# Mixer: three of GpSimd's four softplus subtractions moved into the scan loop, the exponential table loaded behind the last logarithm

## What was changed

GpSimd's loop over four subtractions becomes a function. The first stays where it was. The other three are issued in the scan loop, each behind the product of step n = 3 of the q before, and the wait for all four goes. `finish_delta(q)` now waits for its own subtraction. On ACT a small exponential of a [128, 16] tile, whose result nobody reads, stands behind the last logarithm.

```diff
-            for q in range(B * DT):
+            def small_term(q):
 
                 pool.wait_ge(s_("sp_ln"), q + 1)
                 pool.wait_ge(s_("sp_c"), q + 1)
                 g.tensor_tensor(sp_l[:, q, :], sp_l[:, q, :], du[:, q, :], ALU.subtract).then_inc(s_("sp_small"), 1)
-            pool.wait_ge(s_("sp_small"), B * DT)
+
+            small_term(0)
             pool.wait_ge(s_("bc_ready"), B)
 
             def finish_delta(q):
+                pool.wait_ge(s_("sp_small"), q + 1)
                 g.tensor_tensor(delta[:, q, :], delta[:, q, :], sp_l[:, q, :], ALU.add).then_inc(s_("later_terms"), 1)
...
                 g.tensor_tensor(dBu[:, k % HRING, :], du[:, q, :], Bs[:, k % HRING, :], ALU.mult)\
                     .then_inc(s_("dBu_ready"), 1)
+                if q + 1 < B * DT and n == 3:
+                    small_term(q + 1)
                 if q + 1 < B * DT and n == 5:
                     finish_delta(q + 1)
...
                 sc.activation(sp_l[:, q, :], sp_w[:, q, :], ACT.Ln).then_inc(s_("sp_ln"), 1)
             act.wait_ge(s_("rate_step"), 3)
+            sc.activation(rt[:, 5, :], rt[:, 0, :], ACT.Exp)
             act.wait_ge(s_("sp_relu"), B * DT)
```

## What the kernel has to compute

```python
delta = softplus(delta_r @ W_dt + b_dt)           # [B, L, 256]
A = -exp(A_log)                                    # [256, 16]
deltaA = exp(delta[..., None] * A)
dBu = delta[..., None] * Bm[:, :, None, :] * u[..., None]
# scan over time: h = dA_t * h + dBu_t ; y_t = sum_n h[:, :, n] * C_t[n]
y = ys + u * D
y = y * silu(res)
return y @ W_out
```

## The kernel as it stood

| | us |
|---|---|
| median of three runs | 974.49 |
| the profiled execution | 975.71 |
| its span | 974.1 |
| DVE busy in the span | 747.9 (77%) |
| PE busy | 747.0 (77%) |
| ACT busy | 471.0 (48%) |
| POOL busy | 398.5 (41%) |
| DVE scans, L1277, 64 times | 145.9 |
| DVE weighings, L1283, 64 times | 76.5 |
| POOL products, L701, 64 times | 150.2 |

### One profiled run, no edit

How to read it: one execution, slowest core, us unless ns; L and a number is a source line. 1 busy time by engine, 2 the same in 40 slices (tenths; PEclk the granted TensorE clock), 3 DMA queues, 4 the chain that set the end, 5 groups by cost and what they waited for, 6 DMA issues and landing times.

```text
span 974.1 us, 12148 instructions
## 1 busy us (share of the span) xinstructions
PE 747.0 (77%) x3564; PEld 302.6 (31%) x3564; DVE 747.9 (77%) x1187; ACT 471.0 (48%) x549; POOL 398.5 (41%) x511
## 2 busy tenths in 40 slices
PE   5369999999999999969569971953657667668682
PEld 3212222222222222345447860411222222224211
DVE  3589999999999999555012116788999999998658
ACT  2237777777777777714113222783332323231452
POOL 3526633223322332006705452029977777570000
PEclk9669999999999999967879995955999989899796
DMA  4652122112111113120114313023543434420122
GB/s 124 211 196 55 53 55 54 50 54 54 54 51 52 56 51 87 37 63 28 52 50 139 103 58 92 3 90 129 191 155 130 166 121 166 150 88 0 44 70 60
DMA packets 57430, 83.77 MB, mean 86 GB/s; under 512 B 16211, under 2 KB 35078, under 8 KB 57382
## 3 DMA queue, kind: packets, MB, share of 16 engines
q1 hardware_dynamic: 44450, 66.19, 22.2%
q0 software_dynamic: 9472, 11.09, 3.9%
q10 hardware_dynamic: 3460, 5.89, 1.7%
HBM read 63.58 MB, written 16.16 MB: 82 GB/s over the span
## 4 chain that ended last, share of the span: by engine, by line
PE 39%; DVE 36%; issue 13%; DMA 4%; POOL 4%; ACT 3%; SPq 1%; DVEq 0%; ACTq 0%; POOLq 0%
DVE arena L1024 12%; PE pair L1431 10%; DVE arena L1283 7%; PE pair L1419 7%; PE pair L1510 7%; DVE arena L1277 5%; PE pair L1600 4%; PE pair L1611 4%; POOL slot_x_d L639 3%; DVE xnum L283 1%; DVE ln_stats L271 1%; PE pair L1660 1%; DVE arena L1342 1%; DVE xT L1343 1%; DMA arena<-xT 1%
## 5 line engine op out<-in xcount | busy, mean ns | idle before, releaser
L1024 DVE TENSOR_REDUCE arena<-pair 128x1 f32<-128x512 f32 x512 | 327.3, 686 | 20.6 <-PE pair L1421 16.2
L749 ACT ACTIVATE arena<-pair 128x1024 f32<-128x1024 f32 x256 | 248.1, 1021 | 94.5 <-PE pair L1431 94.5
L701 POOL TENSOR_TENSOR arena<-arena 128x1024 f32<-128x1024 f32 x64 | 150.2, 2355 | 50.7 <-DVE arena L1277 49.3
L1277 DVE TENSOR_TENSOR_SCAN arena<-pair,arena 128x1024 f32<-128x1024 f32 x64 | 145.9, 2281 | 2.7 <-POOL arena L701 2.7
L903 ACT ACTIVATE pair<-arena,alog 128x1024 f32<-128x1024 f32 x64 | 71.5, 1118 | 149.1 <-DVE arena L1277 149.1
L1510 PE MATMUL pair<-arena 128*32 128x512 f32 x1024 | 136.7, 606 | 0.6 <-ACT arena L749 0.6
L1718 PE MATMUL pair<-arena,ident 128*128 128x512 f32 x256 | 128.2, 625 | 11.7 <-DVE arena L1289 11.7
L1431 PE MATMUL pair<-arena 99*128 99x512 bf16 x512 | 134.8, 386 | 0.1
L1419 PE MATMUL pair<-arena 64*128 64x512 bf16 x256 | 102.8, 402 | 30.6 <-DVE arena L1024 22.7
L1421 PE MATMUL pair<-arena 64*128 64x512 bf16 x256 | 102.9, 402 | 0.0
L1709 PE MATMUL pair<-arena,sel 96*128 96x512 bf16 x128 | 40.7, 401 | 77.6 <-DVE arena L1283 72.2
(11 more groups left out here) (259 smaller groups left out, 938.9 us busy)
## 6 DMA issues: line engine op xcount, KB each, us to landing
arena<-b_rows_d SPq DMA_DIRECT2D x64, 512.0 KB, 3.7
arena<-in_L_ffn_w SPq DMA_DIRECT2D x16, 256.0 KB, 2.9
arena<-q_parts_d SPq DMA_DIRECT2D x32, 96.0 KB
arena<-q_parts_d POOLq DMA_DIRECT2D x32, 96.0 KB, 2.4
arena<-k_parts_d SPq DMA_DIRECT2D x32, 96.0 KB
arena<-xT SPq DMA_DIRECT2D x12, 256.0 KB
slot_x_d<-zero ACTq DMA_DIRECT2D x4, 645.0 KB, 8.5
arena<-slot_x_d SPq DMA_DIRECT2D x8, 322.5 KB, 4.1
```

Of the source, the lines that this page charges most:

```text
L701: g.tensor_tensor(dBu[:, k % HRING, :], du[:, q, :], Bs[:, k % HRING, :], ALU.mult)\
L749: sc.activation(probs[:, kt % NPROB, :], st_pair[kt % 2][:, :], ACT.Exp, scale=SCALE)\
L1024: v.reduce_max(mx[:, mslot, n // 2, n % 2:n % 2 + 1], ring_bank[item % 3], AX).then_inc(s_("ring_read"), 1)
L1277: v.tensor_tensor_scan(hh[:, k % HRING, :], dA_pair[k % 2][:, :], dBu[:, k % HRING, :], 0.0, ALU.mult, ALU.add)\
```

## Timing with the edit

Change in run time: -0.59%.

The changed kernel took 969.48 us (median of five runs, 967.76 to 969.85) against 974.49 for the kernel before (five runs, 973.16 to 975.55). The medians are 5.0 us apart. The ratio over all the runs is 0.9941, which is 5.7 us, with a 95% interval of 0.993 to 0.9953, or 4.6 to 6.8 us. Run again beside other kernels it took 968.96 us against 974.98, ratio 0.9936 (0.9923 to 0.995); 5.0 to 5.6 us were expected there and the medians are 6.0 apart.

What follows compares the result with a forecast made beforehand. DVE and GpSimd taking turns bound the front, DVE the loop. Front -6.17 and L1292 +0.6 gave -5.6 us, taking the median from 974.49 to 968.9 us (chance 0.80); range 967.2 to 971.8.

Steps and rivals of the forecast that it cites:

- The parts that the range names: Beyond the forecast, the range allowed 1.3 us of PE clock waits won or lost and 0.8 us of spread between runs.
- Three subtractions leave the front: Ahead of the first scan: L1250, L1267 and L1269 run without GpSimd beside them, so that scan starts 6.17 us earlier.
- The three excesses: Extra durations of L1250, L1267 and L1269 beside GpSimd's subtractions before the first scan: 2.02 + 2.12 + 2.02 us.
- ACT's table load: Before the first scan: ACT finishes earlier than GpSimd's first product with or without the edit, so it is worth 0.
- The moved subtractions hide: In the scan loop: GpSimd's slack covers them, 0.75 us to spare at scan 4 and 0.48 at scan 6.
- L1292: DVE's instruction closing a q: GpSimd's product beside it shifts 0.3 us later at q = 1 and 2, +0.6 us.
- PE's clock: PE's low clock around the loop: clock waits of 1.3 us won or lost, in the range but not the sum.
- R1: Loop: the first moved subtraction misses its 0.48 us of slack and costs 2.3 us; time 971.2 us, chance 0.10.
- R2: Loop: GpSimd's work always holds DVE, all three subtractions cost 2.3 us each; time 975.8 us, chance 0.04.
- R3: Loop start: PE stays at 1.2 GHz and holds DVE, slower; 981.9 us if for the whole first q, chance 0.03.
- R4: Before the loop: something else releases the first scan, so the front doesn't shorten; time 974.5 us, chance 0.03.

## Looking back

### Why the prediction was right

968.9 was forecast, with a range of 967.2 to 971.8; 969.48 and 968.96 were measured. The cause and the main term are as forecast. That the number came within 0.6 us is in part luck: the front gave 6.04 us instead of 6.17 and the loop took 0.17 instead of 0.6, which partly cancel, and the profile's 5.9 us came out as medians 5.0 and 6.0 us apart in two comparisons. The parts that the range names, 1.3 and 0.8 us, would reach down to 966.8 and not 967.2. Point by point:

- *Three subtractions leave the front, -6.17.* Measured -6.04. The three excesses were right (2.02 + 2.13 + 2.03). L1252 took 2.85 instead of 2.61 us because the remaining subtraction began 0.04 us ahead of it and not 0.29 (+0.24), and GpSimd's product started 0.14 us behind L1274 and not 0.22 (-0.08). The steps with two and three subtractions at the front show the cause as well as the size.
- *ACT's table load, 0.* Right: with and without it the profile has the same 6.22 us, and ACT's edit alone moved nothing. The margin without it was 1.4 us, as worked out. Its small exponential took 0.22 us.
- *The moved subtractions hide, by 0.75 and 0.48 us.* No wait of DVE's between the first scan and the first close appears. By the same count (product's end plus 0.12) the margins were 0.69 us at scan 4 (671.11) and 0.40 at scan 6 (677.74). The place behind n = 0, with no margin, paid 2.28 us; what decides is GpSimd's lead.
- *L1292, +0.3 twice.* Measured +0.31 and +0.30 (2.85 and 2.84 against 2.54).
- *PE's clock, a small gain or loss.* The prediction named it for the range and put nothing for it in the sum. It was a gain of 0.34 us at the third close (0.98 against 1.32 us of waiting), and so the loop took +0.17 where +0.6 was forecast (0.61 - 0.34 leaves 0.27; the other 0.1 is spread over the turns). This gain isn't tied to the change by any run: with the same loop order the wait was 0.98, 0.97, 1.12, 0.80 and 1.32 us in five profiles. PE's granted clock also rose sooner after the loop began: C's row for n = 2 took 0.86 us (see the rows below) against 1.06 in the earlier trace rows.

```profile
664.63 1.03 PE L1714 MATMUL pair<-arena,sel 96*128 96x512 bf16 x2 [13.60 <-DVE arena L1288]
665.46 3.62 PE L1723 MATMUL pair<-arena,ident 128*128 128x512 f32 x4
668.87 0.86 PE L1714 MATMUL pair<-arena,sel 96*128 96x512 bf16 x2
669.57 1.88 PE L1723 MATMUL pair<-arena,ident 128*128 128x512 f32 x4
```

Of the rivals, R1 and R2 would show as waits or longer scans. The scans took 2.272 to 2.291 us over all 64 and the first one alone was released by GpSimd. R3 would need PE at 1.2 GHz for many turns; its granted clock was 0.50 from 664.6 to 668.8 us and 0.91 from there to 672. R4 is excluded by the front's 6.0 us. What stays open: what sets the moment of GpSimd's first subtraction against L1252 (0.04 to 0.5 us ahead of it), and with it 0.4 us; and what sets PE's wait at the third close, 0.56 to 1.32 us over the profiles in PE's first order.

### What to carry to other kernels

When an instruction takes two or three times what the same one takes elsewhere in the trace, look at what the neighbouring engine does at that moment before calling it a cost of its own: here VectorE's excess was 2.0 to 2.1 us for each GpSimd instruction of 2.3. Work of GpSimd that isn't needed yet hid here beside VectorE instructions with an input in PSUM, and only from the point where GpSimd had a lead; count that lead slot by slot. And when such a hold is taken away, the next wait is often close behind it, as PE's was at the close of a q: 3.2 us of holds gave 0.6 us alone, and 4.25 us with PE's order changed as well. Last, a microsecond won in one stretch can be read from a trace long before it can be told in the run's time; say which of the two shows it.

### What the runs showed of the hardware

- With both engines busy, DVE and GpSimd alternated one for one: DVE's 1.23 us became 3.25 to 3.36, GpSimd's 2.35 up to 3.32. The last three subtractions before:

```profile
653.78 2.80 POOL L680 TENSOR_TENSOR arena<-arena 128x1024 f32<-128x1024 f32 x1
656.54 3.32 POOL L680 TENSOR_TENSOR arena<-arena 128x1024 f32<-128x1024 f32 x1
659.82 3.32 POOL L680 TENSOR_TENSOR arena<-arena 128x1024 f32<-128x1024 f32 x1
```

They end at 656.58, 659.86 and 663.14, and L1250, L1267 and L1269 of the earlier trace rows at 657.66, 660.93 and 664.22, each 1.07 or 1.08 us behind. The hold was seen on DVE instructions with two SBUF inputs, and on L1252, with one SBUF input and output (0.68 alone, 2.43 to 2.85 held). The scan and the weighing, with one input in PSUM, weren't held in any of the 64 turns: 2.272 to 2.291 and 1.183 to 1.222 us, beside a busy GpSimd or an idle one.

- The table load took 1.28 us, and the next activation began 0.01 to 0.02 us later in each of these runs. The Trainium skill (ScalarE: Activation LUTs, What ACT_TABLE_LOAD costs) states 2.66 us for a switch. By that figure, as an estimate, no margin would be left without the early load: 656.31 + 2.66 + 1.12 = 660.09 against the first scan at 660.07. The trace disagrees: in the run without the edit the exponential was done 1.4 us before that scan.
- In the changed kernel PE waited 3.89 us at the first close of a q. The granted clock was 0.50 from 722.1 to 725.9 us, and the four matmuls there took 3.78 us where they take 1.88 at 1.00; it was back at 1.00 from 729 us on.
